# Half of the softmax denominators summed from the second pass, and the projection as three float32r products

## What was changed

In the first pass ScalarE's exponentials with their row sums stay for the even units only; for the odd ones the logarithm of the sum is set to zero, so that the second pass leaves their probabilities undivided. For these GpSimd adds up the probabilities of the eight key tiles, two TensorE products with a matrix of ones (`sum_keys`) sum over the partitions, VectorE inverts the sums (`invert`), and GpSimd multiplies the copied context with them (`divide`). The context and `W_out` are split into a float32r part and a float32r rest, by a ScalarE copy (`high_context`) and a GpSimd subtraction (`low_context`). The projection of a block is made of three float32r products for each of four pairs, and all twelve stand in the seventh unit. Some buffers share memory with others so that all fits.

```diff
-            at_ln, at_neg, at_proj, at_add = 1, 2, (1, 2, 4, 6), 7
+            at_ln, at_neg, at_sum, at_divide, at_high, at_low = 1, 2, 1, 3, 4, 5
+            at_proj, at_add = {6: (0, 1, 2, 3)}, 7
...
+            def summed(j):
+                return j % 2 == 0
...
             def _(pool):
+                for e in range(2):
+                    pairs = slice(e * QUAD, (e + 1) * QUAD)
+                    pool.wait_ge(a_wo_high, e + 1)
+                    nc.gpsimd.tensor_tensor(wo_l[:, pairs, :], wo[e], wo_h[:, pairs, :],
+                                            ALU.subtract).then_inc(b_wo_low, 1)
...
+                def divide(pb):
+                    rows = odd_tiles(ctx_t[pb % 2])
+                    pool.wait_ge(b_ctx, pb + 1)
+                    pool.wait_ge(b_inv, pb + 1)
+                    nc.gpsimd.tensor_tensor(rows, rows, inverse[:, pb % 2, :].rearrange("p (a q) -> p a q", q=P),
+                                            ALU.mult).then_inc(b_norm, 1)
+                def low_context(pb):
+                    slot = pb % (2 * QUAD)
+                    pool.wait_ge(b_ctx_high, pb + 1)
+                    nc.gpsimd.tensor_tensor(ctx_l[:, slot, :], ctx_t[pb % 2], ctx_h[:, slot, :],
+                                            ALU.subtract).then_inc(b_ctx_low, 1)
+                for n in range(UNITS):
...
+                    if kt == 1:
...
+                        pool.wait_ge(b_exp2, n + 1)
...
+                        nc.gpsimd.tensor_tensor(total, old, new, ALU.add).then_inc(b_sum, 1)
+                    if kt > 1:
+                        pool.wait_ge(b_exp2, n + 1)
+                        pool.wait_ge(b_sum, (TPB - 1) * pb + kt - 1)
+                        nc.gpsimd.tensor_tensor(total, total, new, ALU.add).then_inc(b_sum, 1)
...
                     if j >= 2:
-                        pe.wait_ge(b_exp1, j - 1)
+                        if summed(j - 2):
+                            pe.wait_ge(b_exp1, sums(j - 2))
+                        else:
+                            pe.wait_ge(b_max, j - 1)
...
+                def sum_keys(pb):
+                    pe.wait_ge(b_sum, (TPB - 1) * (pb + 1))
...
+                    for h in range(2):
+                        mm = nc.tensor.matmul(ps[h * DV:(h + 1) * DV, bank_misc, D:2 * D], ones[:, :],
+                                              key_sums[:, pb % 2, h, :], start=True, stop=True)
+                    mm.then_inc(b_den, 1)
...
-                    mm = nc.tensor.matmul(ps[:, bank_misc, 0:D],
-                                          ctx_t[:, QUAD * (quad % 2) + part, pb % QUAD * P:(pb % QUAD + 1) * P],
-                                          wo[:, pairs[part], :], start=(part == 0), stop=(part == QUAD - 1))
+                    slot, cols = QUAD * (quad % 2) + part, slice(pb % QUAD * P, (pb % QUAD + 1) * P)
+                    for i, (c, w) in enumerate(((ctx_h, wo_h), (ctx_h, wo_l), (ctx_l, wo_h))):
+                        mm = nc.tensor.matmul(ps[:, bank_misc, 0:D], c[:, slot, cols], w[:, pairs[part], :],
+                                              start=(part == 0 and i == 0), stop=(part == QUAD - 1 and i == 2))
...
+                def high_context(pb):
+                    act.wait_ge(b_norm, pb + 1)
...
+                    nc.scalar.copy(ctx_h[:, pb % (2 * QUAD), :], ctx_t[pb % 2]).then_inc(b_ctx_high, 1)
...
-                    if n + LEAD - 1 < UNITS:
+                    if n + LEAD - 1 < UNITS and summed(n + LEAD - 1):
                         sum_exp(n + LEAD - 1)
...
                     dve.wait_ge(b_pv, TPB * (pb + 1))
-                    nc.vector.tensor_copy(ctx_t[:, pb % (2 * QUAD), :], ps[:, bank_ctx, :]).then_inc(b_ctx, 1)
+                    if pb >= 2:
+                        dve.wait_ge(b_ctx_low, pb - 1)
+                    nc.vector.tensor_copy(ctx_t[pb % 2], ps[:, bank_ctx, :]).then_inc(b_ctx, 1)
+                def invert(pb):
+                    dve.wait_ge(b_den, pb + 1)
...
+                    nc.vector.reciprocal(inverse[:, pb % 2, :], ps[:, bank_misc, D:2 * D]).then_inc(b_inv, 1)
```

More of the change, by code:

```diff
@@ L135, in layer_kernel @@
         vg = [sb(f"vg_{e}", [P, TPB, DV]) for e in range(KRING)]
-        wo = sb("wo", [P, PAIRS, D])
+        wo_h = sb("wo_h", [P, PAIRS, D], F32R)
+        wo_l = sb("wo_l", [P, PAIRS, D], F32R)
         probs = sb("probs", [P, RING, 2, HT])
+        wo = [probs[:, 2 + e, :, :].rearrange("p a (b n) -> p (a b) n", n=D) for e in range(2)]
         negm = sb("negm", [P, 4, TPB])
@@ L144, in layer_kernel @@
         shift_t = sb("shift_t", [P, 2, SQUARE])
-        ctx_t = sb("ctx_t", [P, 2 * QUAD, HT])
+        ctx_t = [a[:, :, :].rearrange("p a n -> p (a n)")[:, 0:HT] for a in (qk, qkr)]
+        ctx_h = sb("ctx_h", [P, 2 * QUAD, HT], F32R)
+        ctx_l = sb("ctx_l", [P, 2 * QUAD, HT], F32R)
+        key_sums = sb("key_sums", [P, 2, 2, HT // 2])
+        inverse = rope_c[:, :, 0:HT // 2]
+        ones = sb("ones", [P, DV])
         lg = sb("lg", [P, 2, FSET, E])
@@ L158, in layer_kernel @@
         hw_t = sb("hw_t", [NLR + 1, 2, FSET, P])
-        y = sb("y", [P, 2, FSET, D])
+        y = v_out[:, :, 0:FSET, :]
         apart = sem("apart")
@@ L183, in layer_kernel @@
         a_low = sem("a_low")
+        a_wo_high = sem("a_wo_high")
+        b_wo_low = sem("b_wo_low")
         a_stored = [sem(f"a_stored{e}") for e in range(2)]
@@ L188, in layer_kernel @@
         nfirst = 3
-        nweights = 3 + 2 * DC + 5 + 1
+        nweights = 3 + 2 * DC + 5 + 2
         nstores = 1 + 2 * PARTS
@@ L285, in _ @@
                 load(wf[:, :, D + NLR:NF], w_router.rearrange("(c p) e -> p c e", p=P))
-                load(wo[:, :, :], w_out.rearrange("(q p) n -> p q n", p=P))
+                for e in range(2):
+                    rows = slice(e * QUAD * P, (e + 1) * QUAD * P)
+                    load(wo[e], w_out[rows, :].rearrange("(q p) n -> p q n", p=P))
                 load(wlr[0:R, :], b_s)
@@ L295, in _ @@
                     sp.wait_ge(a_stored[par], 1 + 16 * nstores)
-                sp.wait_ge(consts, 3 + KRING)
+                sp.wait_ge(consts, 5 + KRING)
                 fetch_kv(sp, 0)
@@ L308, in _ @@
                     nc.gpsimd.memset(k3[e][:, :].bitcast(F32), 1.0).then_inc(consts, 1)
-                pool.wait_ge(consts, 3 + KRING)
+                pool.wait_ge(consts, 5 + KRING)
                 nh, half = QK // DK, DK // 2
@@ L348, in _ @@
                 nc.vector.memset(neg_half[:, :], -0.5).then_inc(consts, 1)
+                nc.vector.memset(ones[:, :], 1.0).then_inc(consts, 1)
+                nc.vector.memset(lnden[:, :, :], 0.0).then_inc(consts, 1)
                 nc.vector.memset(shift_parts[:, :, :].bitcast(F32), 0.0).then_inc(consts, 1)
@@ L457, in _ @@
                 act.wait_ge(weights_in, 16 * nweights)
+                for e in range(2):
+                    nc.scalar.copy(wo_h[:, e * QUAD:(e + 1) * QUAD, :], wo[e]).then_inc(a_wo_high, 1)
             @block.tensor
@@ L515, in layer_kernel @@
         b_ctx = sem("b_ctx")
+        b_sum = sem("b_sum")
+        b_den = sem("b_den")
+        b_inv = sem("b_inv")
+        b_norm = sem("b_norm")
+        b_ctx_high = sem("b_ctx_high")
+        b_ctx_low = sem("b_ctx_low")
         bank_s1, bank_s2, bank_ctx, bank_misc = 0, 4, 6, 7
@@ L592, in layer_kernel, with sums, odd_tiles @@
             last_step = UNITS - 1
-            at_ln, at_neg, at_proj, at_add = 1, 2, (1, 2, 4, 6), 7
+            at_ln, at_neg, at_sum, at_divide, at_high, at_low = 1, 2, 1, 3, 4, 5
+            at_proj, at_add = {6: (0, 1, 2, 3)}, 7
             def unit(j):
                 return j // TPB, j % TPB // QUAD, j % QUAD, bank_s1 + 2 * (j % 2)
+            def summed(j):
+                return j % 2 == 0
+            def sums(j):
+                return j // 2 + 1
+            def odd_tiles(a):
+                return a.rearrange("p (a e q) -> p a e q", e=2, q=P)[:, :, 1, :]
             def projection(pb):
@@ L653, in _ @@
                                             ALU.add).then_inc(b_biased, 1)
-                for k in range(4):
-                    set_rstd(pool, k, k % 2)
+                def divide(pb):
[10 more added lines that the diff above has]
+                for n in range(UNITS):
+                    pb, kt = n // TPB, n % TPB
+                    new = probs[:, n % RING, :, :].rearrange("p h (a e q) -> p h a e q", e=2, q=P)[:, :, :, 1, :]
+                    total = key_sums[:, pb % 2, :, :].rearrange("p h (a q) -> p h a q", q=P)
+                    if kt == 1:
+                        old = probs[:, (n - 1) % RING, :, :].rearrange("p h (a e q) -> p h a e q", e=2, q=P)[:, :, :, 1, :]
+                        pool.wait_ge(b_exp2, n + 1)
+                        if pb >= 2:
+                            pool.wait_ge(b_den, pb - 1)
+                        nc.gpsimd.tensor_tensor(total, old, new, ALU.add).then_inc(b_sum, 1)
[3 more added lines that the diff above has]
```

(70 more changed lines are left out.)

## The program it belongs to

```python
D_MODEL, N_HEADS, N_KV, D_K, D_V = 256, 16, 4, 16, 64      # x is (4, 1024, 256), float32
qkv = layernorm(x) @ W_attn                                 # q, k, v by heads; q and k rotated (RoPE)
scores = jnp.einsum('bkgqd,bkld->bkgql', qg, k) / D_K ** 0.5
probs = jax.nn.softmax(scores, axis=-1)
ctx = jnp.einsum('bkgql,bkle->bkgqe', probs, v)             # (4, 16 heads, 1024, 64)
x = x + ctx @ W_out + b_out                                 # W_out is (1024, 256)
x = x + ffn(layernorm(x))                                   # low-rank experts with a top-2 router
```

## The kernel as it stood

| what | value |
|---|---|
| measured, median of 3 | 1301.12 us |
| profiled execution, its time / its span | 1300.3 us / 1298.5 us |
| TensorE busy | 1213.4 us (93%) |
| ScalarE busy | 1119.5 us (86%) |
| VectorE busy | 881.8 us (68%) |
| GpSimd busy | 121.9 us (9%) |
| 400 to 700 us: TensorE / ScalarE / VectorE busy | 293.4 / 299.4 / 204.8 us |
| GpSimd sum of two float32 tiles, 128x512 (L652), mean | 1.277 us |

### Its profile

The page is one execution under the profiler, slowest core; times in us unless marked ns, Lnnn a source line. Parts: engine busy times, 40 slices in busy tenths (PEclk is TensorE's granted clock), DMA queues, the critical chain, the costliest instruction groups (busy, mean ns, idle before and its releaser), DMA issues. The chain is left out here.

```text
span 1298.5 us, 17431 instructions
## 1 busy us (share of the span) xinstructions
PE 1213.4 (93%) x5312; PEld 462.1 (36%) x5312; DVE 881.8 (68%) x1477; ACT 1119.5 (86%) x1809; POOL 121.9 (9%) x167
## 2 busy tenths in 40 slices
PE   6886799999999999999999999999999999999887
PEld 4553223333333333333333333333333333333554
DVE  5877666666666666666666666666666666662686
ACT  3444899999999999999999999999999999995121
POOL 6888100000000000000000000000000000000010
PEclk9997699999999999999999999999999999999999
DMA  4657211111111111111111111111111111100011
GB/s 143 190 174 226 60 38 45 43 41 44 44 46 46 45 47 47 47 46 47 47 47 46 47 46 47 47 47 47 47 47 47 47 47 47 35 2 2 24 48 57
DMA packets 64691, 74.31 MB, mean 57 GB/s; under 512 B 25714, under 2 KB 39779, under 8 KB 64611
## 3 DMA queue, kind: packets, MB, share of 16 engines
q1 hardware_dynamic: 64050, 72.54, 20.0%
q10 hardware_dynamic: 560, 0.79, 0.2%
HBM read 53.36 MB, written 19.92 MB: 56 GB/s over the span
## 5 line engine op out<-in xcount | busy, mean ns | idle before, releaser
L790 DVE TENSOR_REDUCE negm<-ps 128x1 f32<-128x1024 f32 x512 | 625.9, 1223 | 328.2 <-PE ps L674 328.2
L751 ACT ACTIVATE ps<-ps,negm 128x1024 f32<-128x1024 f32 x512 | 568.5, 1110 | 10.8 <-DVE negm L790 10.8
L703 PE MATMUL ps<-probs,vg 128*64 128x512 f32 x2048 | 553.9, 619 | 21.5 <-DVE ctx_t L814 11.5
L765 ACT ACTIVATE probs<-ps 128x1024 f32<-128x1024 f32 x512 | 534.6, 1044 | 15.4 <-PE ps L688 13.3
L674 PE MATMUL ps<-k,q 48*128 48x512 f32 x1024 | 261.6, 508 | 16.5 <-ACT ps L751 14.2
L674 PEld LDWEIGHTS ps<-k,q 48*128 48x128 f32 x1024 | 97.2, 187 | 428.2 <-issue 294.7
L688 PE MATMUL ps<-q,k 50*128 50x512 f32 x1024 | 217.1, 420 | 3.3 <-ACT probs L765 0.7
L715 PE MATMUL ps<-wo,ctx_t 128*128 128x256 f32 x512 | 175.7, 428 | 2.6 <-DVE xs L821 1.8
L703 PEld LDWEIGHTS ps<-probs,vg 128*64 128x64 f32 x2048 | 103.2, 135 | 193.2 <-issue 192.8
L571 POOL TENSOR_TENSOR rstd<-var_eps,neg_half 128x2 f32<-128x2 f32 x16 | 11.4, 712 | 1125.3 <-DVE var_eps L556 1125.3
L751 ACT ACTIVATION_READ_ACCUMULATOR ps<-ps,negm 128x1 f32 x512 | 115.0, 225 | 0.0
(11 more groups left out here) (61 smaller groups left out, 490.6 us busy)
## 6 DMA issues: line engine op xcount, KB each, us to landing
q<-qk_parts SPq DMA_DIRECT2D x384, 64.0 KB, 2.6
qk_parts<-parts_t SPq DMA_DIRECT2D x16, 512.0 KB, 4.0
k<-qk_parts SPq DMA_DIRECT2D x64, 128.0 KB
vg<-v_rows SPq DMA_DIRECT2D x32, 256.0 KB, 8.1
xs<-in_L_attn_x_dram SPq DMA_DIRECT2D x8, 512.0 KB, 5.5
v_rows<-v_out SPq DMA_DIRECT2D x8, 512.0 KB, 5.2
k<-qk_parts SPq DMA_DIRECT2D x64, 64.0 KB
q<-shift_rows SPq DMA_DIRECT2D x256, 2.0 KB
```

The source lines that it names most:

```text
L703: mm = nc.tensor.matmul(ps[h * DV:(h + 1) * DV, bank_ctx, :], vg[pb // 2 % KRING][:, kt, :], probs[:, n % RING, h, :], start=(kt == 0), st ...
L751: nc.scalar.activation(tile, tile, ACT.Exp, bias=negm[:, pb % 4, col], accum_out=den[:, pb % 4, col]).then_inc(b_exp1, 1)
L765: nc.scalar.activation(probs[:, n % RING, :, :], ps[:, bank_s2:bank_s2 + 2, :], ACT.Exp).then_inc(b_exp2, 1)
L790: nc.vector.tensor_reduce(negm[:, pb % 4, j % TPB:j % TPB + 1], ps[:, bank:bank + 2, :], AX.XY, ALU.max, negate=True).then_inc(b_max, 1)
```

## Expected

TensorE was taken to bound, ScalarE just behind. Sixty steady blocks losing about 0.1 us cost 6 us, the first four gain about 6, splitting weights costs 2 and the end 4: 1305 us, between 1270 and 1335.

## On the chip

Slower: a run takes 6.5% more time than it did.

The changed kernel takes 1384.82 us (median of 4, 1381.36 to 1388.03) against 1299.75 us of the kernel before in the same runs: ratio 1.0654, 95% interval 1.0621 to 1.0686. It is slower by 85 us.

The account below looks back on a forecast made before the run.

Parts of the forecast that it names:

- three of its terms: Per block: twelve projection passes at 1.85 us, key sums at about 0.58 us, uneven exponentials at 0.3 us.
- TensorE bounds, and its own sum gets shorter: Attention stage: TensorE bounds with ScalarE just behind; TensorE's own sum becomes 0.17 us a block shorter.
- the float32 pass behind that guess: Projection: float32 passes back to back take 0.249 us; the float32r pass was taken as 0.15 us.
- the key sums: TensorE, each block: two added float32 products of 256 columns cost about 0.58 us.
- a projection step: Kernel before: each of four TensorE projection steps a block takes about 0.65 us.
- ScalarE is relieved: Half of the first-pass exponentials go, so ScalarE falls from 15.9 to about 12.5 us a block, copies included.
- The sum had no term for VectorE: Block sum: the forecast gave times for TensorE, ScalarE and GpSimd work, none for VectorE.
- GpSimd's work stays under a block: GpSimd's sums, nine operations at up to 1.28 us, stay under a block.
- The uneven exponentials add 0.3 us: Unit pairs: second scores wait for the exponential before; partly hidden, this adds 0.3 us a block.
- An uneven pair: Two units, one without a first-pass exponential: about 3.55 us, where TensorE alone needs 3.36.
- the two loops of 1.61 and 1.99: A unit's second-scores loop takes 1.61 us without a first-pass exponential, 1.99 us with one.
- 2 and 4 for those two: Costs outside the blocks: splitting the weights ahead 2 us; denominators, division and split at the end 4 us.

## Review

### Why the prediction was wrong

The forecast was 1305 us, between 1270 and 1335, with slower a little likelier than faster; it came to 1384.8 us, 85 us slower.

**Main cause.** The change gave VectorE 1.75 us of reciprocal a block and put GpSimd's additions beside VectorE's small shift operations, which so grew from about 0.7 to 1.9 us. All of it falls in the second to fifth unit of a block. Row maxima come late, the first-pass exponential waits for them, the second-pass exponential stands behind it in ScalarE's order, and TensorE waits. With the reciprocal replaced by a copy and GpSimd's additions and division cut to one column, TensorE's and ScalarE's work unchanged, the kernel took 1310.8 us: 74 of the 85 us. Each alone gave 54 and 33 us.

In these terms the rest of the forecast came out. It let the first four blocks, which have no projection, gain 6 us, 1.5 a block, and the later ones lose 0.1. Blocks without a projection take 14.77 us with both of these cut short, against 16.18 before, and those with one 16.60 against 16.48: a gain of 1.41 and a loss of 0.12. In the changed kernel they take 15.93 and 17.78, about 1.2 us more each. That the rest fits so closely is partly luck, as three of its terms were off and cancelled: two too dear by 0.22 and 0.15 us, one too cheap by 0.36.

**Second cause, the place of the projection.** Before the change four projection steps of about 0.65 us filled waits of TensorE for a ScalarE that was 99.8% busy: a block with them took 16.48 us, one without 16.18. In the changed kernel it is 17.78 against 15.93: the twelve passes in one step leave the waits ahead of them open. Moving three each into the fourth to seventh unit, with nothing else changed, gave 1342.7 us, 42 us less. With the denominators left as they were, the projection in one step took 1381.8 us by itself, 82 more than before, and 1323.4 us when spread. There ScalarE, with all its sixteen exponentials, was full and stood still for 0.79 us a block behind the twelve passes. Whether the gains of the two repairs, 74 and 42 us, add up is open: the two together were not run.

- **TensorE bounds, and its own sum gets shorter.** Right, and more than forecast. The twelve passes were put at 1.85 us and took 1.63 (the float32 pass behind that guess is 0.215 us and not 0.249, which counts the tail of the last one in); the key sums were put at 0.58 and took about 0.43. Eight units at 1.68, these two and about 0.45 us of waiting for the context copy make 15.9 us a block, where the forecast had about 16.2. For the kernel before, the forecast put a projection step at 0.65 us, where its own rows give 2.39 - 1.68 = 0.71; the block that it summed to 16.4 measured 16.48.
- **ScalarE is relieved.** Right in size: 371 us busy in 500 against 499 before, or 13.2 us a block where the forecast had 12.5. With VectorE's reciprocal and GpSimd's tiles cut short a block without a projection takes 14.77 us in place of 16.18, so halving the first pass was worth 1.4 us there. VectorE's lateness took 1.16 of it back (15.93 us), and the projection, at 1.85 us a block and no longer 0.30, more than the rest.
- **The sum had no term for VectorE.** This is the step that failed. The forecast spoke of TensorE, ScalarE and GpSimd only, and did not price the reciprocal. VectorE is busy 77% of the time and far from full. What counts is the few microseconds in which it has two jobs in a row, with only two pairs of first-score banks. With both jobs cut short a block went from 17.78 to 16.60 us, 1.18 less.
- **GpSimd's work stays under a block, so it costs nothing.** The first half is right: 307 us busy in 500. The conclusion, which the forecast drew by giving it no term, is wrong: its tiles made VectorE's operations wait. The Trainium skill, page "SBUF — State Buffer", section "Who interferes with whom", says that a VectorE operation with two SBUF inputs contends with a GpSimd operation that reads SBUF, as copies and casts can in their two-port modes, and that one of the two holds the shared port pair exclusively, for its whole instruction. The trace agrees: a subtraction of 128x8 numbers went from 0.156 to 0.857 us (medians), ending with GpSimd's addition, and back to 0.151 when GpSimd's tiles were one column wide; the maxima out of PSUM kept their 1.22 us.
- **The uneven exponentials add 0.3 us.** The mechanism was right, and the term too small: with VectorE and GpSimd cut short the block is still 0.66 us over TensorE's own sum. There TensorE waits twice a block for a second-pass exponential behind a first-pass one; no run took that order away. An uneven pair was put at 3.55 us; the two loops of 1.61 and 1.99 that it came from make 3.60, so over four pairs 0.96 us before anything is hidden, and not 0.8.
- **The sum, mended:** forecast 16.5 us a block, less 0.3 for cheaper passes and sums, plus 0.36 for the uneven exponentials, plus 1.18 for VectorE: 17.7 us, measured 17.78. The last two terms are differences between these kernels, so that the sum closes proves nothing more. Of the 81 us that the profiled execution grew, 71 lie between the first and the last second-pass exponential, 3.5 ahead of them and 6.5 behind; the forecast had 2 and 4 for those two.

### What to carry to other kernels

When work moves from a full engine to idle ones, look at where in the period it lands and which of its neighbours in that engine's order somebody waits for; a 77% busy engine can hold a loop whose buffers are two deep. Work that fills another engine's waits, as the projection steps did here, should not be gathered into one step because it has become cheaper. And price small operations on VectorE anew when GpSimd gets long ones beside them.

### What the hardware showed that was not expected

- A run of GpSimd operations can hold a small VectorE operation over several of them. At the start of the stage in the changed kernel, GpSimd adds the bias tile after tile, and a 128x8 subtraction that takes 0.156 us before the change stands for 4.65 us, until they are all done:

```profile
131.25 8.58 POOL L699 TENSOR_TENSOR xs<-xs,bo_row 128x512 f32<-128x512 f32 x7
...
135.21 4.65 DVE L926 TENSOR_TENSOR shift<-negm,lnden 128x8 f32<-128x8 f32 x1
...
139.89 0.17 DVE L929 CAST shift_parts<-shift 128x8 fp32r<-128x8 f32 x1
```

- A reciprocal on VectorE is much dearer than a copy: 1.748 us for 128x256 out of PSUM, where a copy of the same tile takes 0.415. The Trainium skill, page "VectorE: DVE Perf Modes", section "First, the fixed hardware budget", says that the pipe divides iteratively with a repeat count of 8. The ratio of the two durations here is 4.2, fixed parts included.
- A float32r pass of 128x128 weights on 256 columns comes every 0.12 us when they stand back to back, against 0.215 us for a float32 pass of the same shape, both at a granted clock of 1.00. A float32 product of this shape is two such passes.
